# An audio tower on one core: order of first loads, a later output projection, and deeper row buffers

**Profiler page.** One profiled execution on the slowest core, in us unless ns is written; L12 is line 12 of the kernel. 1 busy time (PEld: TensorE's weight loads), 2 busy tenths in 40 slices (PEclk: granted clock), 3 DMA queues, 4 the chain that ended last, 5 costly groups with the idle time before them and its releaser, 6 DMA issues. The chain is left out here.

```text
span 1646.8 us, 32509 instructions
## 1 busy us (share of the span) xinstructions
PE 1327.1 (81%) x11238; PEld 1090.1 (66%) x11238; DVE 1130.1 (69%) x2479; ACT 714.1 (43%) x1339; POOL 609.0 (37%) x383
## 2 busy tenths in 40 slices
PE   2998998957776887762688888888887899899986
PEld 2887777846665554432266666666676888888886
DVE  7999993656665359891678787877764645555556
ACT  3656665623332236552344444444434333343432
POOL 0000000243331039991576767676742441111110
PEclk9999999979997798986799999999996999999999
DMA  5243240000000212338113131313111338999985
GB/s 207 103 154 146 109 166 0 1 0 2 0 0 19 88 44 87 129 115 178 67 66 123 62 122 61 122 61 122 65 59 55 152 135 312 355 391 398 399 317 164
DMA packets 62612, 212.18 MB, mean 129 GB/s; under 512 B 13072, under 2 KB 40560, under 8 KB 47184
## 3 DMA queue, kind: packets, MB, share of 16 engines
q1 hardware_dynamic: 59136, 201.92, 33.6%
q0 software_dynamic: 3408, 9.38, 1.5%
HBM read 174.49 MB, written 36.78 MB: 128 GB/s over the span
## 5 line engine op out<-in xcount | busy, mean ns | idle before, releaser
L1779 PE MATMUL b_ps_f<-wb,b_xb 128*128 128x512 bf16 x576 | 140.2, 391 | 40.0 <-POOL b_xb L1658 37.7
L450 PE MATMUL ps_mean<-x,diag 128*128 128x256 f32 x512 | 118.1, 390 | 46.3 <-ACT diag L409 46.3
L2169 PE MATMUL g_u<-g_xg,w_b 128*128 128x128 bf16 x2574 | 151.4, 220 | 0.8 <-issue 0.8
L2169 PEld LDWEIGHTS g_u<-g_xg,w_b 128*128 128x128 bf16 x2574 | 148.3, 98 | 2.0 <-issue 0.9
L450 PEld LDWEIGHTS ps_mean<-x,diag 128*128 128x128 f32 x512 | 98.7, 195 | 65.0 <-ACT diag L409 46.0
L2272 ACT ACTIVATE g_silu<-g_u 128x256 f32<-128x256 f32 x165 | 62.8, 384 | 171.8 <-PE g_u L2169 169.9
L1377 POOL TENSOR_TENSOR h<-h,e_rnd 128x512 f32<-128x512 f32 x64 | 132.4, 2105 | 9.5 <-ACT e_rnd L1433 9.5
L1652 POOL TENSOR_TENSOR b_feat<-b_feat,b_frec 128x2048 f32<-128x2048 f32 x32 | 130.6, 4084 | 0.0
L2124 POOL DMA_INDIRECT expert_outputs<-g_y,g_dest x39 | 37.3, 956 | 242.3 <-DVE g_dest L2352 232.6
L1779 PEld LDWEIGHTS b_ps_f<-wb,b_xb 128*128 128x128 bf16 x576 | 57.4, 100 | 99.1 <-POOL b_xb L1658 38.5
L2180 PE MATMUL g_d<-w_b,g_hb 128*128 128x256 bf16 x935 | 114.8, 278 | 9.6 <-DVE h L2368 8.1
(11 more groups left out here) (265 smaller groups left out, 3121.3 us busy)
## 6 DMA issues: line engine op xcount, KB each, us to landing
w_b<-expert_words SPq DMA_DIRECT2D x40, 2176.0 KB, 7.6
x<-in_x SPq DMA_DIRECT2D x16, 2048.0 KB
b_whole<-in_f_words SPq DMA_DIRECT2D x16, 1224.0 KB, 7.6
expert_words<-b_halves SPq DMA_DIRECT2D x32, 612.0 KB, 4.0
e_grow<-gates SPq DMA_DIRECT2D x8, 1024.0 KB, 4.8
g_xr<-slots SPq DMA_DIRECT2D x39, 130.0 KB
slots<-zero SPq DMA_DIRECT2D x1, 4992.0 KB, 18.6
w_b<-expert_outputs SPq DMA_DIRECT2D x8, 512.0 KB, 7.2
```

What stands on the lines that cost most here:

```text
L450: last = pe.matmul(ps_mean[a.b][:, 0:D], diag[:, a.k, k * P:(k + 1) * P], x[:, a.k, k * D:(k + 1) * D], start=(k == 0), stop=(k == BLK - 1))
L1779: last = pe.matmul(out[:, cols], xb[:, a.b, xh, c * P:(c + 1) * P], wb[:, wh, j, c, cols], start=(i == 0), stop=(i == len(parts) - 1))
L2169: last = pe.matmul(ps_u[n.b][i][:, j * SB:(j + 1) * SB], w(c0, P), x(xh, kc), start=(m == 0), stop=(m == len(parts) - 1))
```

**Starting point.**

- median of 3 unprofiled runs: 1645.36 us
- the profiled execution, its own time / its span: 1648.6 / 1646.8 us
- busy over the span: PE, DVE, ACT, POOL: 1327.1, 1130.1, 714.1, 609.0 us
- first attention, 360 to 520 us: PE busy, DVE busy, granted PE clock: 117.98, 104.01 us, 0.91
- second attention, start of its first product / a stretch inside it, 840 to 880 us: PE busy, granted clock: 785.05 us / 35.68 of 40 us, 1.00
- blocks of the last stage, 1380 to 1430 / 1430 to 1480 us: DMA share, GB/s: 0.96, 358 / 0.96, 380

**Reference program.**

```python
# 1 tokeniser: softmax-weighted mean, deviation and maximum of 16 rows, projected to 256, layer norm, + pos_emb
# 2 linear attention (layer norm first), 16 heads of 16, batches of 16 positions:
Q, K = elu(xWq + bq) + 1, elu(xWk + bk) + 1
out = (Q @ (K^T V)) / (Q @ K.sum + 1e-6)       # per head
out = out @ Wo.T + bo
# 3 mixture of 8 experts, top 2, hidden 352, relu squared, and a shared expert
# 4 causal attention, 16 heads of 64, feature map softmax(f), softmax(-f) of 64 features each
# 5 mixture of 8 experts, top 2, hidden 704: (silu(x Wg) * (x Wu)) @ Wd, and a base expert for all tokens
```

**Change tried.** Four things are changed.
(1) Second attention: the loads of the first two pieces of words are issued ahead of the clearing of `slots`, and ScalarE takes the tokens of tile 0 ahead of splitting the first piece.
(2) First attention, TensorE: the output projection runs one step later, of tile p-3, between the query/key projection and the scores.
(3) First attention, other engines: 1e-6 is added to the denominators by ScalarE, between two halves of its own copies of scores, no longer by VectorE; VectorE's residual moves behind its part of the scores.
(4) Blocks of the last stage: four buffers of rows in place of two, and the loads of rows run four blocks ahead.

```diff
@@ first attention @@
+            def denominators(a):
+                act.wait_ge(S["o_ps"], a.t + 1)
+                wait(act, S["y_ready"], a.t - 1)
+                act.activation(den[:, a.b, :], ps_o[:, D:2 * D], ACT.Identity, bias=eps[:, 0:1]).then_inc(S["den_ready"], 1)
...
                 if has(p, -1):
-                    far(p.at(-1))
+                    far(p.at(-1), (1, 2))
+                if has(p, -2):
+                    denominators(p.at(-2))
+                if has(p, -1):
+                    far(p.at(-1), (3,))
                 if has(p, 1):
                     take_xT(p.at(1))
...
                     project_qk(p)
+                if has(p, -3):
+                    combine(p.at(-3))
                 if has(p, -1):
                     scores(p.at(-1))
...
                     tokens(p.at(1))
-                if has(p, -2):
-                    combine(p.at(-2))
...
-                dve.wait_ge(S["o_ps"], a.t + 1)
+                dve.wait_ge(S["den_ready"], a.t + 1)
                 wait(dve, S["w_ps"], a.t - 1)
-                chain.done(dve.tensor_scalar(out=den[:, a.b, :], in0=ps_o[:, D:2 * D], scalar1=1e-6, scalar2=None, op0=ALU.add))
                 chain.done(dve.reciprocal(rden[:, a.b, :], den[:, a.b, :]))
...
-                if has(p, -3):
-                    residual(p.at(-3))
                 if has(p, 0):
                     features_out(p)
                 if has(p, -1):
                     nearby(p.at(-1))
+                if has(p, -3):
+                    residual(p.at(-3))
@@ second attention @@
+            fetch(tile(0))
+            fetch(tile(1))
             blank = slots.rearrange("(n p) m -> p n m", p=P)
...
-            fetch(tile(0))
-            fetch(tile(1))
             over(sp, 0, NT - 2, step)
...
+            tokens(tile(0), 1, 0)
             words_high(tile(0))
-            tokens(tile(0), 1, 0)
             passes(act, step)
@@ last stage, blocks @@
-        xr = sb("xr", [P, 2, RW])
+        xr = sb("xr", [P, WS, RW])
...
-                wait(sp, S["t_ps"], b - 1)
-                wait(sp, S["dest_ready"], b - 1)
-                sp.dma_start(xr[:, n.b, :], slots[ds(b * SB, SB), :]).then_inc(xr_loaded[n.b], 16)
+                wait(sp, S["t_ps"], b - WS + 1)
+                wait(sp, S["dest_ready"], b - WS + 1)
+                sp.dma_start(xr[:, n.k, :], slots[ds(b * SB, SB), :]).then_inc(xr_loaded[n.k], 16)
 
             def fetch(n):
                 fetch_rows(n)
-                fetch_words(n.at(1))
+                fetch_words(n.at(-1))
...
-            fetch_rows(tile(HU, WS))
-            fetch_rows(tile(HU + 1, WS))
-            over(sp, HU + 2, HU + NB - 1, fetch, per=WS, peel=HU + WS)
-            fetch_rows(tile(HU + NB - 1, WS))
+            for n in range(HU, HU + WS):
+                fetch_rows(tile(n, WS))
+            over(sp, HU + WS, HU + NB, fetch, per=WS, peel=HU + 2 * WS)
+            fetch_words(tile(HU + NB - 1, WS))
```

More of the change, by code:

```diff
@@ L660, in stage_attention0 @@
         ones = sb("a_ones", [P, 2, W])
+        eps = sb("a_eps", [P, 1])
         xn = sb("a_xn", [P, 2, D])
@@ L678, in stage_attention0 @@
         names = ("xn_ready xT_ps xT_ready qk_ps v_ps qk_ready low_in low_ready q_ready k_ready qh_ready v_ready "
-                 "s_ps s_near s_far o_ps y_ready w_ps h_ready moved steps").split()
+                 "s_ps s_near s_far o_ps den_ready y_ready w_ps h_ready moved steps").split()
         S = {n: K.sem("a_" + n) for n in names}
@@ L686, in _ @@
             head_mask(pool, head, HC, D0, masks, 3)
+            pool.memset(eps[:, :], 1e-6)
             pool.memset(v[:, :, :, :], 0.0)
@@ L718, in exps, with far @@
                 act.activation(low[:, a.b, :, :], low[:, a.b, :, :], ACT.Exp).then_inc(S["low_ready"], 1)
-            def far(a):
+            def far(a, quarters):
                 act.wait_ge(S["s_ps"], a.t + 1)
                 wait(act, S["o_ps"], a.t - 1)
-                for g in range(1, Q):
+                for g in quarters:
                     rows = slice(g * W, (g + 1) * W)
@@ L729, in far @@
                                               ACT.Copy, scale=near[rows, s * NPOS:s * NPOS + 1])
-                last.then_inc(S["s_far"], 1)
+                if quarters[-1] == Q - 1:
+                    last.then_inc(S["s_far"], 1)
+            def denominators(a):
+                act.wait_ge(S["o_ps"], a.t + 1)
+                wait(act, S["y_ready"], a.t - 1)
+                act.activation(den[:, a.b, :], ps_o[:, D:2 * D], ACT.Identity, bias=eps[:, 0:1]).then_inc(S["den_ready"], 1)
             def step(p):
@@ L818, in step @@
                     tokens(p.at(1))
-                if has(p, -2):
-                    combine(p.at(-2))
             tokens(tile(0))
             passes(pe, step)
+            combine(tile(NT - 1))
         @block.vector
@@ L872, in normed @@
             def normed(a):
-                chain.start(a.t * 2)
-                dve.wait_ge(S["o_ps"], a.t + 1)
+                chain.start(a.t)
+                dve.wait_ge(S["den_ready"], a.t + 1)
                 wait(dve, S["w_ps"], a.t - 1)
-                chain.done(dve.tensor_scalar(out=den[:, a.b, :], in0=ps_o[:, D:2 * D], scalar1=1e-6, scalar2=None, op0=ALU.add))
                 chain.done(dve.reciprocal(rden[:, a.b, :], den[:, a.b, :]))
@@ L1584, in _, with fetch @@
         def _(sp):
+            def fetch(a):
+                wait(sp, low_ready, (a.t - 1) * 2)
+                sp.dma_start(whole[:, a.b, :], ins["f1_words"][:, ds(a.t * CW, CW)]).then_inc(whole_loaded[a.b], 16)
             with nc.allow_non_contiguous_dma(reason="a gate of 8 columns, once"):
                 sp.dma_start(K.wg[:, :, :], ins["f1_gate"].rearrange("(c p) e -> p c e", p=P)).then_inc(K.wg_loaded, 16)
+            fetch(tile(0))
+            fetch(tile(1))
             blank = slots.rearrange("(n p) m -> p n m", p=P)
@@ L1593, in _ @@
                 sp.dma_start(blank[:, :, D:RW], tail[:, :, :]).then_inc(K.slots_cleared, 16)
-            def fetch(a):
-                wait(sp, low_ready, (a.t - 1) * 2)
-                sp.dma_start(whole[:, a.b, :], ins["f1_words"][:, ds(a.t * CW, CW)]).then_inc(whole_loaded[a.b], 16)
             def store(a):
@@ L2035, in stage_moe1 @@
         stored = K.sem("g_stored")
-        xr_loaded = [K.sem(f"g_xr_loaded{b}") for b in range(2)]
+        xr_loaded = [K.sem(f"g_xr_loaded{b}") for b in range(WS)]
         got = [K.sem(f"g_got{q}") for q in range(NT // QT)]
@@ L2149, in transposes @@
                 b = n.t - HU
-                pe.wait_ge(xr_loaded[n.b], (n.half - HU // 2) * 16 + 16)
+                pe.wait_ge(xr_loaded[n.k], (n.turn - HU // WS) * 16 + 16)
                 wait(pe, S["xg_ready"], b)
@@ L2154, in transposes @@
                         i = hl * DC + c
-                        last = pe.transpose(ps_t[:, i * P:(i + 1) * P], xr_rows[:, n.b, i * P:(i + 1) * P], identb[:, :])
+                        last = pe.transpose(ps_t[:, i * P:(i + 1) * P], xr_rows[:, n.k, i * P:(i + 1) * P], identb[:, :])
                 last.then_inc(S["t_ps"], 1)
@@ L2341, in destinations @@
                 b = n.t - HU
-                tail = xr[:, n.b, D:RW]
-                dve.wait_ge(xr_loaded[n.b], (n.half - HU // 2) * 16 + 16)
+                tail = xr[:, n.k, D:RW]
+                dve.wait_ge(xr_loaded[n.k], (n.turn - HU // WS) * 16 + 16)
                 wait(dve, sent_out[n.b], (n.half - HU // 2 - 1) * 16)
```

**After the run.** Faster: a run takes 3.8% less time than it did.

The kernel after takes 1585.01 us (median of 4 runs, 1584.17 to 1585.29), the kernel before 1645.96 us (median of 4, 1644.24 to 1653.23). The ratio is 0.9621, with a 95% interval of 0.9592 to 0.9650. The profiled execution has a span of 1583.4 us against 1646.8.

The account below looks back on a forecast made before the run. TensorE was taken to bound both attentions, sharing that place with the DMA queue in the blocks. The sum 1645.4 - 27 - 27 - 5 gave 1586 us; it predicted 1587 us, range 1572 to 1607.

Parts of the forecast that it names:

- Start of the second attention, minus 27 us: Second attention, start: tokens first and no wait for words let the first product start at about 758; 20 to 28 us.
- land ahead of their first use: Second attention, start: the first piece of words lands near 761 us, before it is first used.
- steps of 9.2 us in place of 10.9, minus 27 us: First attention: 16 steps shorten because TensorE stops idling about 2.6 us for VectorE's division; 15 to 36 us.
- The forecast feared that denser work would lower the clock: First attention: denser TensorE work might bring the clock from 0.91 to 0.72, plus 46 us.
- The forecast's new wait of 0.5 to 1 us for the next tokens: First attention, each step: ScalarE waits for the sums before its last copies and takes the next tokens after them.
- the quotient ready long before its use: First attention: with the output projection one step later, VectorE's quotient is long there.
- "DMA is the limit", minus 5 us: Blocks: rows no longer queue behind words, but DMA at share 1.00 and 400 GB/s bounds them; 0 to 12 us.
- all the holes at 25 us: Blocks: filling every hole would give 25 us, half at the start, where loads of words wait for free slots.
- Second attention otherwise unchanged: Second attention, pipeline over its tiles: forecast difference 0, with no term in the sum.
- The sentence on a slower kernel: Both attentions: a lower clock, plus 46 us first and plus 29 us second, gives about 1661 us; slower had chance 0.02.

**Why the prediction was right in its total, and where it was wrong.**

The forecast was 1587 us (its sum gives 1586), made of minus 27 (first attention), minus 27 (start of the second) and minus 5 (blocks), with a range of 1572 to 1607; the kernel takes 1585.01. That the total came out so close is luck, as two errors nearly cancel: the blocks gave 18 us more than forecast, and the second attention gave back 14.5 that the sum did not have.

The main causes of the measured 61 us are three separate waits, each shown by doing its part alone. TensorE no longer waits for the first piece of expert words at the start of the second attention (alone: 1623.25 us against 1650.89). Its output projection in the first attention no longer waits for VectorE's division (alone, with the 1e-6 left on VectorE: 1618.51 against 1648.35). The rows of blocks no longer arrive late in the last stage (alone: 1628.59 against 1650.89). These three come to 79.8 us; moving the 1e-6 to ScalarE and the residual to a later place took 6.4 us of it back in the first attention and some 11 us in the second, where it flipped an order.

- *Start of the second attention, minus 27 us: right.* The first product came 5.8 us after the stage began, in place of 33.3. Alone the part is worth 27.6 us. The words were forecast to land ahead of their first use and did not quite: they landed 6.1 us after their issue, and ScalarE waited 1.55 us for them, but the first product did not. In the kernel before the same load took 17.8 us to land, from 763.5 to 781.4 us, behind the clearing of `slots`. So the clearing cost twice, in SyncE's queue and in the transfer.
- *First attention, steps of 9.2 us in place of 10.9, minus 27 us: right in sum, not in its terms.* The steps before took 9.6 and 10.9 us in turn, and the forecast took the long one for all. From the first to the last output projection the mean was (518.7 - 370.7) / 15 = 9.9 us before and (489.3 - 372.2) / 15 = 7.8 after. What the forecast left out is TensorE's clock. It idled 2.4 to 2.8 us in nearly every step, and behind every second of these idle times it was granted 0.50, so that four products took 2.08 us in place of 1.13. The forecast feared that denser work would lower the clock; with the idle time gone the clock over the stage rose from 0.89 to 0.96 and TensorE's busy time fell from 127.4 to 119.9 us, 7.5 of the 28.9. The forecast's new wait of 0.5 to 1 us for the next tokens came, with 0.65 to 0.74 us, but 0.47 to 0.55 us of it stand in the kernel without the 1e-6 on ScalarE too. The forecast also took the whole rearrangement for one gain, with the quotient ready long before its use. The later projection alone shortened the stage from 174.2 to 138.9 us; the 1e-6 on ScalarE and the later residual gave 6.4 of that back, with the quotient ready 0.14 us ahead of a projection that had waited for it, in place of 0.63 (step of 8.06 us against 7.49).
- *Blocks, "DMA is the limit", minus 5 us: the step that failed.* The forecast read a DMA share of 1.00 at 400 GB/s as a ceiling, put all the holes at 25 us and took half of them to lie at the start, out of reach. The blocks gave 22.8 us, nearly all holes; 7.7 of them lie in the first 11 of 38 steps from block to block. With four buffers of rows, loaded four blocks ahead, and nothing else changed the blocks took 227.5 us, where the kernel before had 251.0 and three others with the old blocks 247.6 to 252.7. They ran at 393 GB/s over the whole stretch, and in its steady part the kernel after moved 419. At 2.49 MB a block (419 GB/s times 5.94 us) 400 GB/s was what blocks of 6.2 us asked for. The limit before was a loop over two blocks: destinations of a block, load of rows behind 2176 KB of words (7.4 to 9.7 us to land), transposes, next destinations. DMA is a limit all the same, only a higher one: at 419 GB/s a block takes 5.94 us and starts 0.22 us after its words have landed, where TensorE with words at hand takes 5.76. That costs 4.5 of the 228 us; by the same 2.49 MB, TensorE could take 432 GB/s (an estimate). The Trainium skill, page "Perfetto Trace Analysis", section "Identifying the Most-Contended Engine", warns that with 16 DMA engines occupancy misleads; by that rule, the trace agrees: the share rose only from 0.93 to 0.96 while the rate rose by 9%.
- *Second attention otherwise unchanged: wrong by 14.5 us.* The sentence on a slower kernel priced a lower clock there at 29 us. The clock did read 0.93 in place of 0.97, but it went along with another cause. VectorE's maximum and GpSimd's multiply meet once in each step; where the multiply starts 20 ns ahead, the maximum takes 4.68 us in place of 1.23, and that step is 1.6 us longer. A single wait that puts the multiply behind the maximum took the kernel from 1585.0 to 1576.8 us, the stage from 477.4 to 467.7 and its clock to 0.95. Some 3.5 us of the 14.5 belong to the one profile of before, which had this stage at 462.9 us where four other kernels with the old order had 466.1 to 466.9. In that profile the multiply is first in one of the sixteen meetings, in the four others in two.

Open: why the order flips. The multiply is first in seven of sixteen meetings in both kernels in which ScalarE adds the 1e-6 and VectorE has one instruction less in the first attention, and in one or two in the five that keep these two engines' programs there, the one with the denser first attention among them. So it goes with those programs and not with TensorE's density; how an edit 230 us earlier moves two engines by 0.1 us against each other was not tried, nor whether the 1e-6 or the later residual does it. The three gains, taken alone, do not add up to the microsecond either: the median of the kernel before was 1645.96, 1650.89 and 1648.35 us in the three comparisons.

**What to carry to other kernels.**

Read a DMA limit from bytes over time against what the consumer could ask for, not from the busy share, and follow the small load: 130 KB behind 2176 KB set the pace of 39 blocks. Two buffers more, filled earlier, freed 20 to 25 us; the rows still took 9.7 us to land (median), but nobody waited. A busy share of 1.00 on TensorE can hide a short wait as well: compare the length of equal steps, here 5.76 and 5.94 us. Where VectorE and GpSimd both work in SBUF, look at which of the two starts first whenever they meet within a few hundred ns, and fix the order with a wait that makes the longer one go second, as the short one loses most. Do the parts of a change one at a time: here the 1e-6 on ScalarE with the later residual, one part of four, cost 10 to 12 us beside the later projection, in a change that won 61.

**What the hardware showed that I had not expected.**

- The order of two starts 20 to 110 ns apart decides whether a maximum over 128x2048 f32 takes 1.23 or 4.68 us. The kernel after and the one with its first attention alone have the same order in all sixteen meetings.
- TensorE came back at a granted clock of 0.50 behind an idle time of 2.66 us in a stage that was otherwise at 1.00, and had 1.00 again some 3.4 us later; behind idle times of 0.65 us it stayed at 1.00. But the length of the idle time does not decide it alone: behind 2.50 us, one step earlier, it stayed at 1.00, and in the kernel with only the start of the second attention changed it fell behind those of 2.50 us and stayed behind those of 2.66 (four products 2.07 and 1.13 us).
- The DMA engines moved 400 GB/s at a share of 1.00 in the kernel before and 419 GB/s, at a share that the profile gives as 1.02, in the same stage of the kernel after, with the same transfers.
